# Second attention: keys split in the projection, queries, keys and values kept on chip

## What was changed

`project` splits the keys as it splits the queries (k_high, k_low by ScalarE and DVE), in the order of columns, and leaves q, k and v in SBUF. Each head's strips are filled by twelve transfers from SBUF to SBUF of 16 rows each (`send_rows`), six for queries and six for keys; those of head 0 are issued half by SyncE and half by ScalarE. Three heads are sent at the start, and then one after a unit as buffers come free. POOL copies values straight from SBUF and splits no keys in layer two. The clearing of the strips and of the value buffers is done by POOL during the projection (`prepare`, `clear`); in layer one `prefetch` calls `clear`, so the memsets that DVE made at the start of `run` move to POOL there as well.

```diff
+def send_rows(eng, strips, rows, sources, h, per_strip, loaded):
+
+
+    at = HD * (h % 8)
+    for n in strips:
+        cols = slice(0, T) if per_strip is None else slice(n * per_strip, (n + 1) * per_strip)
+        for m, src in enumerate(sources):
+            row = STRIP * n + HD * m
+            eng.dma_start(rows[row:row + HD, :].bitcast(F32), src[at:at + HD, h // 8, cols].bitcast(F32)).then_inc(loaded, 16)
...
-        pool.wait_ge(self.v_loaded, 16 * (h + 1))
+        if self.v_sb is None:
+            pool.wait_ge(self.v_loaded, 16 * (h + 1))
+            v = self.v_in[:, :].rearrange("p (k d) -> p k d", d=HD)
+        else:
+            v = self.v_sb[:, h, :, :]
         if h >= self.nb:
             pool.wait_ge(self.o_full, 2 * (h - self.nb + 1))
-        v = self.v_in[:, :].rearrange("p (k d) -> p k d", d=HD)
         z = self.zeros[:, :].rearrange("p (k d) -> p k d", d=HD)
         pool.tensor_tensor(self.v_ext[:, b, :, 0:HD], v, z, ALU.add).then_inc(self.v_ready, 1)
+
+    def clear(self, pool):
+
+        pool.memset(self.q_rows[:, :, :].bitcast(F32), 0.0).then_inc(self.q_set, 1)
+        pool.memset(self.max_bf[:, :, :, :, :], 0.0).then_inc(self.turn_const, 1)
+        pool.memset(self.v_ext[:, :, :, :], 0.0).then_inc(self.v_const, 1)
+        pool.wait_ge(self.v_const, 1)
+        pool.memset(self.v_ext[:, :, :, HD:HD + 1], 1.0).then_inc(self.v_const, 1)
...
+    def prepare(self, block):
+
+
+        @block.gpsimd
+        def _(pool):
+            pool.memset(self.zeros[:, :], 0.0).then_inc(self.zeros_ready, 1)
+            pool.memset(self.k_rows[:, :, :].bitcast(F32), 1.0).then_inc(self.k_set, 1)
+            self.clear(pool)
...
-            load_q(sp, q_rows[:, 0, :], 0, self.q_loaded[0])
-            for h in range(1, nb):
-                load_q(sp, q_rows[:, h, :], h, self.q_loaded[h])
-            for h in range(1, self.early + 1):
-                sp.wait_ge(self.k_split, 2 * h)
-                self.load_k(sp, h)
-                sp.wait_ge(self.v_ready, h)
-                self.load_v(sp, h)
-            sent = self.early + 1
+            if not raw:
+                sp.wait_ge(self.k_set, 1)
+            load_q(sp, (0,), q_rows[:, 0, :], k_rows[:, 0, :], 0, self.q_loaded[0])
+            for h in range(1, first_heads):
+                load_q(sp, (0, 1), q_rows[:, h, :], k_rows[:, h, :], h, self.q_loaded[h])
+            got = first_heads
+            if raw:
+                for h in range(1, self.early + 1):
+                    sp.wait_ge(self.k_split, 2 * h)
+                    self.load_k(sp, h)
+                    sp.wait_ge(self.v_ready, h)
+                    self.load_v(sp, h)
+            sent = self.early + 1 if raw else H
             for u in range(us):
                 h, half = u // 2, u % 2
                 sp.wait_ge(self.o_full, u + 1)
                 sp.dma_start(self.o_dram[h, :, half * QH:(half + 1) * QH], self.o_out[:, half, :]).then_inc(self.o_stored[half], 16)
-                if half == 1 and h + nb < H:
-                    load_q(sp, q_rows[:, h % nb, :], h + nb, self.q_loaded[h % nb])
+                if got < min(H, nb + (u + 1) // 2):
+                    load_q(sp, (0, 1), q_rows[:, got % nb, :], k_rows[:, got % nb, :], got, self.q_loaded[got % nb])
+                    got += 1
...
             for h in range(1, self.early):
-                self.split_keys(pool, h)
+                if raw:
+                    self.split_keys(pool, h)
                 self.copy_v(pool, h)
             done = self.early
...
-                    pe.wait_ge(self.k_split, 2 * h + 2)
+                    if raw:
+                        pe.wait_ge(self.k_split, 2 * h + 2)
...
-            dve.memset(self.v_ext[:, :, :, :], 0.0).then_inc(self.v_const, 1)
-            dve.wait_ge(self.v_const, 1)
-            dve.memset(self.v_ext[:, :, :, HD:HD + 1], 1.0).then_inc(self.v_const, 1)
-            dve.memset(self.max_bf[:, :, :, :, :], 0.0).then_inc(self.turn_const, 1)
             dve.tensor_copy(self.ident_r[:, :], self.ident[:, :]).then_inc(self.turn_const, 1)
...
+            act.wait_ge(self.q_set, 1)
+            if not raw:
+                act.wait_ge(self.k_set, 1)
+            load_q(act, (1,), q_rows[:, 0, :], k_rows[:, 0, :], 0, self.q_loaded[0])
...
-def project(nc, psum, tag, h_t, w, names, q_high, q_low, q_out=None, k_out=None, v_out=None):
+def project(nc, psum, tag, h_t, w, names, highs, lows, v_sb=None, attention=None):
+
...
-        pieces = [(i, c, half) for i in range(1 if k_out is None else 2) for c in range(DC) for half in range(2)]
-
-        if q_out is not None:
-            @block.sync
-            def _(sp):
-                heads = P // HD
-                for c in range(DC):
-                    sp.wait_ge(high_done, 2 * c + 2)
-                    sp.wait_ge(low_done, 2 * c + 2)
-                    for at, src in ((0, q_high), (HD, q_low), (2 * HD, q_high)):
-                        sp.dma_start(q_out[heads * c:heads * (c + 1), at:at + HD, :], src[:, c, :].bitcast(F32)).then_inc(stored, 16)
-                for c in range(DC):
-                    sp.wait_ge(k_taken, 2 * c + 2)
-                    sp.dma_start(k_out[c * P:(c + 1) * P, :], k_sb[:, c, :]).then_inc(stored, 16)
-                sp.wait_ge(v_taken, TT)
-                sp.dma_start(v_out.rearrange("h p n -> p h n"),
-                             v_sb[:, :, :, :].rearrange("p h t d -> p h (t d)")).then_inc(stored, 16)
-                sp.wait_ge(stored, 16 * (4 * DC + 1))
+        pieces = [(i, c, half) for c in range(DC) for i in range(len(highs)) for half in range(2)]
+        if attention is not None:
+            attention.prepare(block)
 
         @block.tensor
         def _(pe):
             for n, (i, c, half) in enumerate(pieces):
-                if 4 <= n < 8:
+                if n >= 4:
                     pe.wait_ge(low_done, n - 3)
                 for k in range(DC):
...
             for n, (i, c, half) in enumerate(pieces):
-                cut = slice(half * 512, (half + 1) * 512)
                 act.wait_ge(full, n + 1)
-                if i == 0:
-                    act.activation(q_high[:, c, cut], psum[:, 4 + n % 4, :], ACT.Copy, scale=0.25).then_inc(high_done, 1)
-                else:
-                    act.activation(k_sb[:, c, cut], psum[:, 4 + n % 4, :], ACT.Copy).then_inc(k_taken, 1)
-            if v_out is not None:
+                act.activation(highs[i][:, c, half * 512:(half + 1) * 512], psum[:, 4 + n % 4, :], ACT.Copy,
+                               scale=0.25 if i == 0 else 1.0).then_inc(high_done, 1)
...
-                if i > 0:
-                    continue
                 cut = slice(half * 512, (half + 1) * 512)
                 dve.wait_ge(high_done, n + 1)
-                dve.scalar_tensor_tensor(q_low[:, c, cut], psum[:, 4 + n % 4, :], 0.25, q_high[:, c, cut],
+                dve.scalar_tensor_tensor(lows[i][:, c, cut], psum[:, 4 + n % 4, :], 0.25 if i == 0 else 1.0, highs[i][:, c, cut],
                                          ALU.mult, ALU.subtract).then_inc(low_done, 1)
-            dve.wait_ge(low_done, 2 * DC)
+            dve.wait_ge(low_done, len(pieces))
...
-            project(nc, psum, "p1", h_t, wqkv, 3, q_high, q_low, q1, k1, v1)
-        with ExitStack() as part:
             o4 = part.enter_context(nc.sbuf_tensor("o4_1", [P, DC, 4, T], F32))
             with ExitStack() as core:
-                attention = Attention(nc, core, psum, ident, ident_bf, "a1", T // P, 6, k1, v1, o1)
-
-                def load_q(sp, rows, h, loaded):
-                    for n in range(2):
-                        sp.dma_start(rows[STRIP * n:STRIP * n + MROW, :].bitcast(F32), q1[h, :, :]).then_inc(loaded, 16)
-
+                v_sb = core.enter_context(nc.sbuf_tensor("v_sb", [P, H, TT, HD], F32))
+                attention = Attention(nc, core, psum, ident, ident_bf, "a1", T // P, 6, o1, v_sb=v_sb)
+                q_high, q_low, k_high, k_low = (core.enter_context(nc.sbuf_tensor(f"{n}1", [P, DC, T], F32R))
+                                                for n in ("q_high", "q_low", "k_high", "k_low"))
+
+                def load_q(eng, strips, q_rows, k_rows, h, loaded):
+                    send_rows(eng, strips, q_rows, (q_high, q_low, q_high), h, None, loaded)
+                    send_rows(eng, strips, k_rows, (k_high, k_high, k_low), h, T // 2, loaded)
+
+                with ExitStack() as front:
+                    wqkv = front.enter_context(nc.sbuf_tensor("wqkv", [P, DC, 3, D], F32))
+                    normalise(nc, psum, "n2", x, ident, False, mod_col[:, 10:12], mod_col[:, 8:10], h_t,
+                              loads=[(wqkv[:, :, :, :].rearrange("p c i n -> p c (i n)"), chunks(i["wqkv1"]))])
+                    project(nc, psum, "p1", h_t, wqkv, 3, (q_high, k_high), (q_low, k_low), v_sb, attention)
                 with nc.Block() as block:
-                    attention.prefetch(block)
```

(65 more changed lines are left out.)

## The computation

```python
x = jnp.transpose(query, (1, 0, 2)).reshape(sq * b, h)
mixed = x @ Wqkv.T
mixed = mixed.reshape(sq, b, nh, 3, hn)
q, k, v = mixed[..., 0, :], mixed[..., 1, :], mixed[..., 2, :]
...
attn = jnp.einsum('gqd,gkd->gqk', q, k) * norm
attn = jax.nn.softmax(attn, axis=-1)
ctx = jnp.einsum('gqk,gkd->gqd', attn, v)
...
out = ctx @ Wproj.T + bproj
```

## Where the time went without the edit

| what | value |
|---|---|
| time, median of 3 runs | 2126.62 us (2124.57 to 2134.29) |
| profiled execution, its own time and its span | 2117.84 us, 2116.0 us |
| PE, DVE, ACT, POOL busy | 83%, 67%, 51%, 25% of the span |
| layer two: projection's first matmul to the last taking of sums | 914.58 to 1270.0 us |
| one maximum of a chunk (L393, DVE), mean | 1220 ns |
| transfer of a_q_rows from q_high (layer one), issue to landing | 2.4 us |
| stretch 988 to 1080 us: PE busy, granted clock | 43.72 of 92 us, 0.69 |
| stretch 1213 to 1270 us: PE busy, granted clock | 55.02 of 57 us, 0.92 |

### Its profile

How to read it: one execution, slowest core, us unless ns; L and a number is a source line. 1 busy time by engine, 2 the same in 40 slices (tenths; PEclk the granted TensorE clock), 3 DMA queues, 4 the chain that set the end, 5 groups by cost and what they waited for, 6 DMA issues and landing times. The chain is left out here.

```text
span 2116.0 us, 28258 instructions
## 1 busy us (share of the span) xinstructions
PE 1746.9 (83%) x9835; PEld 1051.8 (50%) x9836; DVE 1427.0 (67%) x1894; ACT 1085.5 (51%) x2169; POOL 526.8 (25%) x541
## 2 busy tenths in 40 slices
PE   3599999999999983445468891599999999859997
PEld 3144343343434323232123331488888888748886
DVE  5589999999999934624346763666666666656665
ACT  1078777777877771222235670345455544424432
POOL 3323432343234101213233311211111111002223
PEclk7599999999999995675768995699999999959998
DMA  3211111111111022133112213100000000023432
GB/s 105 49 50 40 44 53 50 43 43 52 47 48 38 16 90 66 41 119 65 51 49 72 68 66 98 39 14 20 20 8 20 20 12 10 1 52 114 120 106 65
DMA packets 54448, 110.17 MB, mean 52 GB/s; under 512 B 8761, under 2 KB 23097, under 8 KB 52819
## 3 DMA queue, kind: packets, MB, share of 16 engines
q1 hardware_dynamic: 52835, 106.07, 17.3%
q10 hardware_dynamic: 1520, 2.88, 0.5%
HBM read 79.33 MB, written 23.31 MB: 49 GB/s over the span
## 5 line engine op out<-in xcount | busy, mean ns | idle before, releaser
L393 DVE TENSOR_REDUCE a_max_part<-psum 128x1 f32<-128x1024 f32 x640 | 757.7, 1220 | 186.1 <-PE psum L296 180.7
L443 ACT ACTIVATE a_probs<-psum 128x512 f32<-128x512 f32 x1280 | 668.8, 604 | 200.3 <-PE psum L347 198.9
L347 PE MATMUL psum<-a_q_max,a_k_rows 51*128 51x512 f32 x1280 | 456.1, 494 | 8.7 <-ACT a_probs L443 7.3
L347 PEld LDWEIGHTS psum<-a_q_max,a_k_rows 51*128 51x128 f32 x1280 | 183.7, 192 | 406.7 <-ACT a_probs L443 308.8
L336 PE MATMUL psum<-a_probs,a_v_ext 128*32 128x512 f32 x2560 | 359.0, 635 | 0.0
L296 PE MATMUL psum<-a_k_rows,a_q_rows 48*128 48x512 f32 x1280 | 317.0, 449 | 49.3 <-DMA a_q_rows<-q 23.8
L296 PEld LDWEIGHTS psum<-a_k_rows,a_q_rows 48*128 48x128 f32 x1280 | 150.6, 201 | 85.7 <-DVE a_max_part L393 33.5
L168 POOL TENSOR_TENSOR a_k_rows<-a_k_in,a_k_rows 16x2048 fp32r<-16x2048 f32 (+1 forms) x64 | 187.3, 2926 | 4.9
L1518 PE MATMUL psum<-high_t_parts,high_gu 128*128 128x512 f32 x600 | 146.5, 395 | 6.8 <-DVE high_t_parts L1612 6.8
L254 POOL TENSOR_TENSOR a_max_bf<-a_neg_max,a_zeros 128x8 bf16<-128x8 f32 x64 | 14.5, 227 | 488.7 <-issue 470.1
L1223 PE MATMUL psum<-wide_k_t,wide_q_t 128*128 128x512 f32 (+3 forms) x576 | 131.2, 355 | 1.7 <-DVE wide_id_bf L1422 1.7
(11 more groups left out here) (175 smaller groups left out, 2056.4 us busy)
## 6 DMA issues: line engine op xcount, KB each, us to landing
o<-a_o_out SPq DMA_DIRECT2D x64, 256.0 KB, 2.0
a_k_in<-in_k SPq DMA_DIRECT2D x32, 256.0 KB
gu_in<-in_w_gu SPq DMA_DIRECT2D x25, 256.0 KB, 2.9
a_q_rows<-q SPq DMA_DIRECT2D x32, 192.0 KB, 3.5
high_cw<-cw SPq DMA_DIRECT2D x24, 256.0 KB, 3.9
a_k_in<-in_k SPq DMA_DIRECT2D x32, 128.0 KB
a_v_in<-in_v SPq DMA_DIRECT2D x16, 256.0 KB, 12.7
a_q_rows<-q_high SPq DMA_DIRECT2D x64, 64.0 KB, 2.4
```

The source lines that it names most:

```text
L347: pe.matmul(psum[:, self.bank_of(self.filling(j)), :], k_rows[rows, b, k0:k0 + P], self.q_max[rows, u % 2, :], start=True, stop=True).then ...
L393: dve.tensor_reduce(self.max_part[:, u % 2, c // self.nch, c % self.nch:c % self.nch + 1], psum[:, 2 * (n % 2):2 * (n % 2) + 2, :], AX.XY, ...
L443: act.activation(self.probs[:, p % self.pring, :], psum[:, self.bank_of(self.filling(j)), :], ACT.Exp).then_inc(self.exp_done, 1)
```

## Expected

The prediction took POOL's preparation of the next head, its waits and key splits, to bound second-layer attention. It summed 88 us saved in the steps and 22 us at the front to 110 us, giving 2017 us, range 2002 to 2042.

## Timing with the edit

New time over old: 0.944, so faster.

The changed kernel takes 2005.84 us (median of 4 runs, 2003.74 to 2017.24) against 2125.6 us before: a ratio of 0.944, with a 95% interval of 0.9395 to 0.9484. It is faster by 120 us, and the forecast of 2017 us with its range of 2002 to 2042 holds it. The profiled execution took 2003.74 us; its span is 2001.9 us, 114.1 less than before. The two differences part because the profiled execution of before, 2117.84 us, was 7.8 us quicker than its median and that of the changed kernel 2.1 us quicker.

A forecast was written before the change was run, and what follows sets the result against it.

The forecast's parts named there:

- POOL's waits and splits set the pace: Second attention: POOL's wait for V, copy and key splits hold units at 9.1 us; without them about 5.7 plus remnants.
- 6 us for the copy of the values: Second attention: V's copy waits for the head buffer, delaying the maxima by under 1 us in ten heads, 6 us.
- 7 us for a low clock at first: Second attention: TensorE's clock is still low at the start of the steps, adding 7 us.
- 4 us for SyncE's many small issues: Second attention: SyncE issuing many small transfers adds 4 us to the steps.
- Its three terms: Additions to the second attention's 31 steps: values copy 6 us, low clock 7 us, SyncE's issues 4 us.
- 177 us: Second attention: the 31 steps between takings of sums at 5.70 us each, before remnants are added.
- 194 us: Second attention: forecast length of the 31 steps with remnants, instead of 282.5 us, 88 saved.
- first sums 22 us earlier: Front of second attention: without DRAM stores and loads back, the first sums come near 965 us, 22 us earlier.
- first maxima: Front of second attention: issues from near 934, 3.8 us for six per queue, 2.4 to land, maxima near 941.
- The way to the other side: Second attention: slow-landing transfers, heads every 19 us instead of 11.4, fifteen taking 285 us; 2130 us total; slower given 0.02.

## Review

### Why the prediction was right, and where its terms were off

The main cause of the 120 us: in the second attention the preparation of the next head stood in the chain between two units, and the change takes it out. Of the 114.1 us by which the profiled spans differ, 98.2 come from the 31 steps between takings of sums (282.5 to 184.3 us) and 20.0 from the stretch between the projection's start and the first sums (77.4 to 57.4 us).

Which part of the preparation: both, the work and the waits for transfers, in about equal shares. The measure for it is 174.5 us, which the steps take when nothing holds them up (the changed kernel with a head sent after every second unit). With the splitting work put back on the changed kernel's POOL, without transfers, they took 223.3 us, 48.8 more. With the transfers and waits of before, but only 8 of 512 columns split, they took 229.1 us, 54.6 more. The kernel before took 282.5 us, 108.0 more, and the two parts make up 103.4 of these. The change saved 98.2 and not 108.0 because it brings a delay of 9.8 us of its own, told below. The two parts act at different times. Early, when POOL prepared a head in every unit, SyncE issued the loads only after the sums of the unit, and the circle of sums, loads, values, maxima and next sums lasted 16.8 us, 13.7 with the work cut; the same work without the loads is hidden (5.70 us a unit). Late, when a head's buffer is freed only by the sums, the 4.1 us of copy and splits fall between the sums and the next maxima and make a head last 16.1 us with transfers and 17.3 without, instead of 11.4; with the work cut it lasted 12.2.

Point by point:

- The prediction said that POOL's waits and splits set the pace and that 5.70 us a unit, seen where no head was prepared, would be the pace after. Right: 23 of the 31 steps are 5.70 us to within 0.02.
- It added 6 us for the copy of the values, which waits for a buffer. It measured nothing: the copy alone, 0.46 us, fits between sums and maxima, and no matmul of TensorE waited for POOL in these steps.
- It added 7 us for a low clock at first. The first two steps are 6.14 and 5.68 us: less than half a microsecond over 5.70. PE works closely from the first unit on, and the granted clock is 0.80 from 957 to 988 us where it was 0.55.
- It added 4 us for SyncE's many small issues. This is the step that failed, for it measured 10: SyncE sends a head after each of the first six units, and the four steps that follow cost 8.9 us more than their pace. With a head sent after every second unit the 31 steps take 174.5 us instead of 184.3, and side by side the kernel took 1993.45 us instead of 2006.03. Twelve issues of 0.63 us and a store make 8.15 us against a unit of 5.7; the prediction had the price of the issues, and priced heads that come late instead of a store that waits. Its three terms made 17 us together where 10 were lost, and steps of 5.70 us to the very end would have been 177 us where the undisturbed ones took 174.5, since the last step is 3.64 us; so 194 us stood for the 184.3 measured. That two terms were too dear and one too cheap brought the sum nearer to the measured time than its parts were, which is luck.
- It expected the first sums 22 us earlier, since the stores to DRAM and the loads back are gone. From the projection's start they are 20.0 us earlier; the first issue came at 934.90 us as said, but the sixth transfer of a queue was issued at 939.6 rather than 937.8, and the first maxima came at 943.7, not 941.
- The way to the other side that it named, small transfers that land so slowly that heads starve PE, did not happen; PE waited for strips only at the start. But it named the right queue, SyncE's, with stores of sums behind twelve issues of a head. It took comfort in the first attention, where six issues a head did no harm; but a unit there lasts 21.3 us (sums at 132.30 and, three units later, at 196.24 us in the kernel before) and here 5.7.
- Data on chip is not by itself the gain in the steps. With split queries and keys through DRAM, four issues a head, the steps took 174.4 us and the kernel 2013.5 us: 18 us at the front are lost, 10 us of queueing are won.

The Trainium skill, page "DMA: Bandwidth & Descriptors", section "Rules for kernel authors", says that issuing from several engines does not help bandwidth and only saves the sequencer's issue time. The trace bears on the second half: it was issue time on SyncE, 0.63 us a transfer, and not the DMA engines, busy for 0.46 of the time between 988 and 1080 us, that held the sums up: with the heads sent more sparsely they were busy for 0.41 of it, and the stores landed as fast (2.2 us). No run here moved the issues to another queue.

Open: why the stretch from the last sums to the end is 2.6 us longer, which no experiment touched. The merge's first loads start 19.0 us after the last sums where it was 16.6; counted from the last but one they start after 22.7 us and 22.4, so most of it is a last step of 3.64 us instead of 5.78 that does not bring the merge forward. Why it does not was not looked into. And the clock was not set apart from the work and the waits: between 988 and 1080 us it was granted at 0.69 before and 0.94 after, at 0.78 with the work put back, and its share is inside the figures above.

### What to carry to other kernels

An engine that is idle for half of a stage can still set its pace: look at what its idle time waits for, and whether its work comes between the end of one unit and the release of the next. The pace after such a change can be read from the part of the old trace where the work is absent; what remained here was a queue, so compare the issue time of what one queue sends per unit, stores included, with the length of a unit. Before moving data on chip for the sake of the steps, ask whether an earlier load by fewer and larger transfers would do: here the direct way won 18 us at the front, where nothing hides the trip, and nothing in the steps.

### What the runs showed of the hardware

- At the end of the first attention, with the maxima done and PE still 0.8 to 0.9 busy, the granted clock fell from 1.00 to 0.50 (2.4 to 1.2 GHz) at moments that differ between executions of the same program: near 771 us and near 785 us in two profiles of the changed kernel. In that of the kernel before it fell only between 790 and 795 us, when the last sums had been taken (791.14 us). The last sums of the changed kernel's two executions were 9.7 us apart, as much as the smaller effects here, so these are read from stretches of the trace and from kernels run side by side.
- A transfer between two places of SBUF over 16 rows took 0.63 us to issue from start to start, one from DRAM to SBUF over 48 rows 0.46 us.
- The copy of the identity took 3.85 us on DVE in the kernel before, while POOL was clearing the query strips, and 0.23 us after the change, when POOL had finished. The Trainium skill, page "SBUF — State Buffer", section "SBUF: two separate sides", says that POOL shares a pair of ports with DVE's instructions of a 2-port mode, and that whichever of the two starts first holds it for its whole instruction. The traces agree: the slow copy ends at 952.15 us, 0.08 us after POOL's clearing. The row of before:

```profile
946.85 5.22 POOL L189 MEMSET a_q_rows<- 128x6144 f32 x1
...
948.30 3.85 DVE L414 CAST a_ident_r<-ident 128x128 fp32r<-128x128 f32 x1
```

and the row of after:

```profile
934.88 0.23 DVE L454 CAST a_ident_r<-ident 128x128 fp32r<-128x128 f32 x1 [6.27 <-PEq L727]
```
